# A transformer block with linear attention: a new order of the first three tiles, and inverse denominators spread in two fp32r parts

**Trace summary.** How to read it: one execution, slowest core, us unless ns; L and a number is a source line. 1 busy time by engine, 2 the same in 40 slices (tenths; PEclk the granted TensorE clock), 3 DMA queues, 4 the chain that set the end, 5 groups by cost and what they waited for, 6 DMA issues and landing times.

```text
span 248.3 us, 9618 instructions; the slowest of 8 cores (246.0 to 248.3 us)
## 1 busy us (share of the span) xinstructions
PE 217.2 (87%) x3543; PEld 173.4 (70%) x3543; DVE 188.0 (76%) x426; ACT 139.3 (56%) x285; POOL 115.2 (46%) x211
## 2 busy tenths in 40 slices
PE   7599949589996899999968999999969999999870
PEld 2278536456975778798847788897857887887760
DVE  5769679682799786778988766567997787887774
ACT  2257582077654675759536484779446635536560
POOL 4220243192095454528392335354572553855343
PEclk9979997799999999999985999999976999999997
DMA  5996000000000000000000000000000000000001
GB/s 125 296 294 219 3 1 4 3 1 0 5 0 3 23 6 3 21 5 22 7 21 3 24 4 21 4 3 24 3 24 4 26 6 20 24 4 23 21 22 44
DMA packets 7197, 8.48 MB, mean 34 GB/s; under 512 B 624, under 2 KB 6768, under 8 KB 7152
## 3 DMA queue, kind: packets, MB, share of 16 engines
q1 hardware_dynamic: 6864, 7.61, 10.2%
q10 hardware_dynamic: 288, 0.26, 0.3%
HBM read 5.77 MB, written 2.10 MB: 32 GB/s over the span
## 4 chain that ended last, share of the span: by engine, by line
PE 48%; DVE 20%; issue 13%; ACT 10%; DVEq 4%; POOL 3%; ACTq 1%; POOLq 0%
PE ps L1071 8%; PE ps L1182 7%; PE ps L1211 6%; PE ps L1222 5%; PE ps L1405 5%; PE ps L1286 3%; PE ps L1081 3%; DVEq L681 3%; PE ps L1262 3%; PE ps L1103 2%; DVE qk_sum L731 2%; PE ps L1276 2%; ACT q_par L444 2%; DVE uT L837 2%; DVE ln_stats L680 2%
## 5 line engine op out<-in xcount | busy, mean ns | idle before, releaser
L314 POOL TENSOR_TENSOR ln_ve<-ln_mv,eps_col 128x1 f32<-128x1 f32 x40 | 12.9, 322 | 84.8 <-DVE ln_mv L683 84.8
L1222 PE MATMUL ps<-w_projT,uT 128*128 128x256 f32 x240 | 32.1, 283 | 0.6 <-ACT uT L399 0.6
L1222 PEld LDWEIGHTS ps<-w_projT,uT 128*128 128x128 f32 x240 | 29.4, 188 | 2.4 <-issue 2.2
L478 ACT ACTIVATE hid_u<-ps,x_rstd 128x512 f32<-128x512 f32 x30 | 20.6, 687 | 15.5 <-PE ps L1182 15.5
L356 POOL TENSOR_TENSOR probs<-raw,causal_sub 128x512 f32<-128x512 f32 x16 | 20.9, 1308 | 16.2 <-ACT raw L399 16.2
L837 DVE TENSOR_TENSOR uT<-ps,uT 128x512 fp32r<-128x512 f32 x30 | 19.7, 687 | 8.3 <-ACT uT L399 8.1
L503 ACT ACTIVATE hid_sq<-hid_u,hid_neg_mean 128x1024 f32<-128x1024 f32 x15 | 17.3, 1154 | 11.2 <-DVE hid_neg_mean L822 11.2
L1211 PE MATMUL ps<-ident,hid_u 128*128 128x128 f32 x120 | 19.1, 299 | 4.1 <-DVE hid_u L830 3.4
L830 DVE SCALAR_TENSOR_TENSOR hid_u<-hid_u,hid_neg_mean,ln_w_rows 128x512 f32<-128x512 f32 x30 | 21.3, 748 | 1.6
L1405 PE MATMUL ps<-w_oT,oT 128*128 128x256 f32 x64 | 18.7, 419 | 4.1 <-DVE oT L976 3.9
L399 ACT ACTIVATE uT<-ps 128x512 fp32r<-128x512 f32 x30 | 17.1, 596 | 8.2 <-PE ps L1211 7.9
(11 more groups left out here) (166 smaller groups left out, 527.1 us busy)
## 6 DMA issues: line engine op xcount, KB each, us to landing
out<-out_sb SPq DMA_DIRECT2D x16, 128.0 KB, 1.7
x_all<-x SPq DMA_DIRECT2D x3, 512.0 KB, 10.6
hid_u<-w_fc_t SPq DMA_DIRECT2D x1, 1024.0 KB, 10.4
v_pad<-w_proj_t SPq DMA_DIRECT2D x1, 1024.0 KB, 14.0
k_tok<-w_kqv_t SPq DMA_DIRECT2D x3, 256.0 KB, 6.3
ln_w_rows<-ln_w SPq DMA_DIRECT2D x1, 512.0 KB, 9.6
x_all<-x ACTq DMA_DIRECT2D x2, 128.0 KB, 3.6
x_all<-x SPq DMA_DIRECT2D x2, 128.0 KB, 2.6
```

The lines of the kernel that those rows point to most:

```text
L478: sc.activation(hid_of(n)[:, half * HALF_F:(half + 1) * HALF_F], ffn_bank(n)[half], ACT.Gelu, scale=x1_rstd[:, n % 4:n % 4 + 1], accum_out ...
L1222: op = te.matmul(y_out(n), uT_of(n, i)[:, c * P:(c + 1) * P], w_projT[:, c], start=i == 0 and c == 0, stop=i == 1 and c == FC - 1)
```

**Old kernel.**

- time before, median of 3 runs: 250.34 us (250.06 to 250.39)
- the profiled execution's own time: 250.12 us
- its span on the slowest core: 248.3 us (246.0 to 248.3 on the eight)
- busy, share of the span: TensorE 87%, VectorE 76%, ScalarE 56%, GpSimd 46%
- chain that ended last: TensorE 48%, VectorE 20%, issue 13%, ScalarE 10%

**Reference program.**

```python
# attention: x is (16, 1024, 256), 16 heads of 16
q = elu(x @ Wq.T) + 1;  k = elu(x @ Wk.T) + 1;  v = x @ Wv.T
out = einsum('blhd,blhde->blhe', q, cumsum(einsum('blhd,blhe->blhde', k, v), axis=1))
denom = clip(einsum('blhd,blhd->blh', q, cumsum(k, axis=1)), 1e-6, None)
attn = (out / denom[..., None]).reshape(Bx, Lx, 256) @ Wo.T
# FFN: weights are rounded to -1, 0, 1 at half of their mean magnitude
ffn = layernorm(gelu(x @ ternary(W_fc).T), ln_w, ln_b) @ ternary(W_proj).T
# the block (LN: layer norm without weights)
x = x + LN(attention(LN(x)))
x = x + LN(FFN(LN(x)))
```

**Patch.** It touches two things. First, work of the first three tiles and ahead of them changes its place or its engine: the constants causal_sub and head_rows go to ScalarE, the clearing of v_pad to GpSimd; both cuts are made at once, early in tile 1; the rounding of w_fc goes behind the attention output oT of tile 1, that of w_proj into tile 2; the splitting of xnT goes from the end of tile 0 into tile 1; the second half of the centring, the first hidden layer and the bias go to later places in tiles 2 and 3. proj_nat has memory of its own. Second, the inverse denominators are split into a high and a low fp32r part, and `spread_den` multiplies each of the two with head_rows, now fp32r too, and adds them in PSUM. The diff, cut to its core:

```diff
-        head_rows = sb("head_rows", [P, 2, KH, P])
+        den_inv_hi = sb("den_inv_hi", [P, P], F32R)
+        den_inv_lo = sb("den_inv_lo", [P, P], F32R)
+        head_rows = sb("head_rows", [P, 2, KH, P], F32R)
...
-        proj_nat = v_pad[:, 1].rearrange("p r h c -> p (r h c)")
+        proj_nat = sb("proj_nat", [P, FC * D])[:]
...
+            pl.memset(v_pad[:, 0].rearrange("p r h c -> p (r h c)"), 0.0).then_inc(v_pad_clear, 1)
...
+                if b == 0:
+                    pl.memset(v_pad[:, 1].rearrange("p r h c -> p (r h c)"), 0.0).then_inc(v_pad_clear, 1)
...
+                    if T <= 1:
+                        inv_std("ln1", T + 1)
+                    if T == 1 or T and not after_front:
                         inv_std("ln3", T)
...
-                    if first and t == 1:
-
-                        pool.wait_ge(tern_ready, 4)
-                        pl.memset(v_pad[:, 1].rearrange("p r h c -> p (r h c)"), 0.0).then_inc(v_pad_clear, 1)
...
         @block.scalar
+            act.wait_ge(consts_ready, 1)
+            for s in range(2):
+                op = copy(causal_sub[s * SUB:(s + 1) * SUB], causal[s * SUB:(s + 1) * SUB, s * SUB:(s + 1) * SUB])
+            op.then_inc(causal_sub_ready, 1)
...
+                    op = copy(head_rows[own, i].rearrange("p a (h c) -> p a h c", c=HD),
...
-            v_out(1, bank_g1, 0, 0)
             k_tok_out(0, bank_g0, 0, 0)
...
             op.then_inc(q_par_rest, 1)
+            v_out(1, bank_g1, 0, 0)
...
+                    if T == 3:
+                        act.wait_ge(bias_spread, 1)
+                        copy(bias_rows[:], bank_s[0][:, 0:D]).then_inc(bias_ready, 1)
                     raw_out(T)
+                    if T == 2:
+                        fc_out(1)
...
                     if first and t == 0:
                         k_tok_out(1, bank_x[0], 0, 0)
                         w_o_means()
+                        abs_sums(0, fc_nat, fc_loaded, w_projT[:].rearrange("p c d -> p (c d)"))
...
                     if early:
-                        if r == 1:
-                            kq_out_exp(0, bank_g0, blk)
-                        elif r == 2:
+                        if r == 2:
                             act.wait_ge(v_pad_clear, 2)
...
                         if r == 0:
-                            abs_sums(0, fc_nat, fc_loaded, w_projT[:].rearrange("p c d -> p (c d)"))
                             act.wait_ge(abs_summed, 1)
                             abs_sums(1, proj_nat, proj_loaded, w_projT[:].rearrange("p c d -> p (c d)"))
                             xnT_out(0, bank_x[0], blk)
...
                         elif r == 1:
+                            kq_out_exp(0, bank_g0, blk)
                             kq_out_exp(1, bank_s[3], blk)
+                            kq_out_exp(2, bank_s[2], blk)
+                            kq_out_exp(3, bank_s[1], blk)
+                            keep_gelu()
                             fc_out(0)
-                            kq_out_exp(2, bank_s[2], blk)
-                            act.wait_ge(bias_summed, 1)
-                            copy(bias_pair[:], bank_s[0][0:2, 0:D]).then_inc(bias_pair_ready, 1)
-                            fc_out(1)
-                            act.wait_ge(bias_spread, 1)
-                            copy(bias_rows[:], bank_s[0][:, 0:D]).then_inc(bias_ready, 1)
-                            kq_out_exp(3, bank_x[1], blk)
-                            keep_gelu()
                         elif r == 2:
                             v_out(1, bank_s[3], blk, b)
                             k_tok_out(0, bank_s[2], blk, b)
+                            act.wait_ge(bias_summed, 1)
+                            copy(bias_pair[:], bank_s[0][0:2, 0:D]).then_inc(bias_pair_ready, 1)
...
         @block.vector
+                reached(dve, den_inv_ready, blk + 1)
+                ve_.tensor_copy(den_inv_hi[:], den_inv[:]).then_inc(den_hi_ready, 1)
+                reached(dve, den_hi_ready, blk + 1)
+                ve_.tensor_tensor(den_inv_lo[:], den_inv[:], den_inv_hi[:], ALU.subtract).then_inc(den_lo_ready, 1)
...
+            def cuts(bank):
...
+            def ternary(n, half, nat, tern):
+
+                cols = slice(half * F, (half + 1) * F)
+                below_cut = below[:] if n == 0 else tern[:, cols]
...
-            for pair in range(2):
-                first_norms(0, pair)
+            first_norms(0, 0)
+            dve.wait_ge(consts_ready, 1)
+            ve_.tensor_reduce(parity[:], headblock[:].rearrange("p (q e c) -> p e q c", e=2, c=HD)[:, :, :, 0],
+                              axis=AX.X, op=ALU.add).then_inc(consts_ready, 1)
...
+            first_norms(0, 1)
...
-            sum_k(1, 0, 0)
...
             op.then_inc(q_par_ready, 1)
+            sum_k(1, 0, 0)
             multiply_qk(0, 0)
...
                     if T == 1:
-                        cuts(0, bank_g0)
-                        ternary(0, 0, fc_nat, fc_flat)
+                        cuts(bank_g0)
+                        split_xnT(0, bank_x[0], nblk)
+                        split_xnT(1, bank_x[1], nblk)
                     if front and r == 3:
                         multiply_qk(nblk, nb)
                     if not last and T:
                         normalised("ln1", xn[:, b, r], x_all[:, TPB + t], t + 1).then_inc(xn_ready, 1)
+                    if T == 2:
+                        ternary(1, 0, proj_nat, proj_flat)
...
-                        for pair in range(2):
-                            first_normalised(1, pair)
-                        ahead_moments(0)
+                        first_normalised(1, 0)
                     if T:
                         split_x1T(T - 1)
-                    if first and t == 1:
-                        ternary(0, 1, fc_nat, fc_flat)
-                        cuts(1, bank_x[0])
                     reached(dve, num_done, T + 1)
                     reached(dve, den_rows_ready, T + 1)
                     ve_.tensor_tensor(oT[:].rearrange("p a (s t) -> p s a t", s=2),
...
                             read_kv(state_add[:], kv_out.rearrange("p s (a c) -> p s a c", a=KH), T + 2)
                         else:
                             read_kv(state[:, 1], kv_out[:, 0].rearrange("p (a c) -> p a c", a=KH), T + 2)
+                    if T == 0:
+                        first_normalised(1, 1)
+                        ahead_moments(0)
+                    if T == 1:
+                        ternary(0, 0, fc_nat, fc_flat)
...
-                    if first and t == 1:
-                        for half in range(2):
-                            ternary(1, half, proj_nat, proj_flat)
+                    if T == 1:
+                        ternary(0, 1, fc_nat, fc_flat)
+                    if T == 2:
+                        ternary(1, 1, proj_nat, proj_flat)
...
-                    if early and r == 0:
-                        split_xnT(0, bank_x[0], nblk)
-                        split_xnT(1, bank_x[1], nblk)
-                    if first and t == 0:
...
         @block.tensor
-                    pe.wait_ge(head_rows_ready, 2)
-                reached(pe, den_inv_ready, g + 1)
+                    pe.wait_ge(head_rows_ready, 1)
+                reached(pe, den_lo_ready, g + 1)
                 rows = slice(r // 2 * SUB, (r // 2 + 1) * SUB)
                 for a in range(KH):
-                    op = te.matmul(bank_g1[:, D + a * P:D + (a + 1) * P], head_rows[rows, r % 2, a],
-                                   den_inv[rows], start=True, stop=True, skip_group_check=True)
+                    for part in (den_inv_hi, den_inv_lo):
+                        op = te.matmul(bank_g1[:, D + a * P:D + (a + 1) * P], head_rows[rows, r % 2, a], part[rows],
+                                       start=part is den_inv_hi, stop=part is den_inv_lo, skip_group_check=True)
                 op.then_inc(den_spread, 1)
...
-            keep_clock(19, bank_s[0])
+            keep_clock(16, bank_s[0])
...
-                if T == 2:
-                    pe.wait_ge(bias_ready, 1)
...
+                            elif j == 1 and T == 2:
+                                pe.wait_ge(kq_halved, 8)
+                            elif j == 0 and T == 3:
+                                pe.wait_ge(bias_ready, 1)
...
+                    if T == 3:
+                        spread_bias()
...
-                    if T >= 2:
+                    if T >= 3:
                         hidden_half(0, T - 2)
                         hidden_half(1, T - 2)
+                    if T == 2:
+                        centre_fc(1)
...
-                        if r == 1:
-                            reached(pe, xnT_lo_ready, ng * KH + KH)
-                            total_abs(1, bank_x[0])
-                            pe.wait_ge(cut_step, 1)
-                            project_kq(0, bank_g0, ng)
-                        elif r == 2:
+                        if r == 2:
```

(119 more changed lines are left out.)

**Predicted.** VectorE was taken to set the end of the lead-in, TensorE to bound the steady stretch. Lead-in 4.4, fewer constants 0.3 and spread 1.0 summed to 5.7 us, so 250.3 becomes 244.6 us, range 241.5 to 248.4.

**Effect.** Change in run time: +3.2%.

The changed kernel took 258.18 us (257.41 to 259.65, 4 runs) where the kernel before took 250.37 us in the same runs (medians of 4): 1.0323 times as long, 95% interval 1.0269 to 1.0376. The forecast was 244.6 us, with a range to 248.4.

What follows compares the result with a forecast made beforehand.

Steps and rivals of the forecast that it cites:

- waits on VectorE: Lead-in: TensorE waits twice for oT, 3.9 us, and 2.4 us for x1; most of 6.3 us can go.
- the price of the spread: Steady stretch: 0.71 us a tile now, 0.52 in two parts; counted as 0.07 a tile, 1.0 us over 15 tiles.
- a clock of 0.68 in one 10 us stretch: TensorE, 40 to 50 us, restarting after waits: costs some 2 us, of which a part can go.
- The mechanism of the lead-in: Up to about 60 us: oT ahead of the rounding, x1 ahead of splitting xnT; net gain 4.4 us.
- given back in tile 2: No VectorE work vanishes; w_proj's rounding, about 4.1 us, moves into tile 2, so 2 to 4 us return there.
- the 4.7 us that the forecast gave the order: Lead-in: 4.4 us net from the new order and 0.3 us from fewer constants ahead of the first statistics.
- The rival named: Tiles 2 and 3 take back moved work; fp32r matmuls cost 1.13 us a tile, a third showing: 252 us; slower 0.09.

**Why the prediction was wrong.**

**What decided the time was left out of the sum.** The prediction of 244.6 us counted waits on VectorE and the price of the spread. It did not mention the six new matmuls on zeros, two between the first transposes and four ahead of the projections of k and q, though the change contains them. They are the main cause of the measured time. With them the changed kernel took 1.032 of the time before, and all eight cores fell to the lower clock in every execution. Without these six alone it took 0.990 where no core fell (in 3 of 7 executions two did), a difference of 4.2% or about 10.5 us. The kernel before with nothing but the changed groups of zeros took 1.037. They fill TensorE's gaps ahead of the first projections in part, all eight cores start these at 2.4 GHz, where six of the eight had started at 1.2, and at about 18 to 20 us the granted clock falls to 0.81 and doesn't come back to full until about 180 us. From 80 to 130 us TensorE is busy for 49.8 of 50 us, so there the lower clock goes straight into the time.

**The clock was counted as a gain alone.** The prediction took a clock of 0.68 in one 10 us stretch as a cost that fewer waits would give back. With the zeros of before, that cost hardly went: from 40 to 60 us the clock was 0.86 as a mean of the eight cores, and 0.84 in the kernel before. And a half clock can be worth having: in the profiled execution of the kernel before at least one core of each pair of neighbours began the first projections at half clock, for about 4 us or more, and none had the lower clock of 160 us. In the eight traces, looked at core by core, 0.81 came to a pair of neighbouring cores when both had projected at full clock from 12 to 18 us (0.98 to 1.00), and to no pair with one such core. In a trace without the six matmuls, cores 0 and 1 by chance both did: their spans were 256.4 and 256.5 us, those of the other six 243.8 to 245.2. That the six bring the lower clock is shown by leaving them out; that it takes both cores of a pair is read from the traces and not tested.

Of this the Trainium skill has a rule, in TensorE: Matmul & The Clock Gate, Part 1: a limit of peak current takes a whole die to 13/16 of the clock once a third core on it runs dense matmuls, and holds it while the load lasts. The level agrees, 13/16 being 0.8125 and the rows showing 0.81. The rest differs here: all eight cores of the kernel before run at 1.00 from 80 to 100 us, 96 to 97% busy; two cores of a die can have 0.81 while the other two have 1.00; and it ended at about 180 us with TensorE still fully busy. The measurement decides.

**The mechanism of the lead-in was right, its size was not.** The forecast let oT of tile 1 pass the rounding of the first FFN weight, and that came about: it started 8.0 us sooner (37.65 for 45.64 us) and TensorE's waits for oT fell from 3.9 to 0.4 us, while 2.8 us of new waits came in. It took 2 to 4 us of the gain as given back in tile 2 and kept 4.4. With the old zeros, at the old clock, 8.0 us of lead at the x1 of tile 1 were 2.0 us one tile later: 6 us were given back. The rounding that moved into tile 2 was the named part, and about 1.5 us went where its second half lies; the larger part, 4.5 us, was not foreseen: VectorE waits 6.5 us, where it was 2.8, for the first hidden layer, which now stands behind the centring and the projection of v, and TensorE ran those at a granted clock of 0.50. Even without the six matmuls the whole change gave 2.4 us (0.990), not 5.7. How much the new order would give alone is not settled: two times of it, 249.46 and 250.04 us, give no interval; the median of the eight cores' spans was about 2.8 us shorter than before, below the 4.7 us that the forecast gave the order.

**The spread in two parts was a cost, not a gain of 1.0 us.** On TensorE it was near the estimate: 0.66 us a tile instead of 0.71. The term missed VectorE: splitting the inverse in two adds 0.73 us between the reciprocal and the next operation at the head of each block of four tiles, and there VectorE is on the path to x1. Alone in the kernel before, the two-part spread cost 0.75% (0.45 to 1.05), about 1.9 us; how much of it those heads make is not shown.

**The rival named was right in one half, and neither half was the cause.** It had the kernel slower, at 252 us, by the moved rounding and the bias coming back in full and by narrow fp32r matmuls of 0.28 us each. The first came near: 6 of 8 us came back, and TensorE now waits 1.4 us for the bias. The second did not: 0.27 us is what a row gives as length of one, but four overlap to 0.66 us.

**What to carry to other kernels.**

Read every filler matmul of a diff as a possible change of the clock, and look at the granted clock by core before any engine's waits: here a lower clock under unchanged work cost more than any wait. A warm TensorE at the start was not free in this kernel, whose cores all begin dense work at the same moment; a few microseconds at half clock there can be the cheaper choice, and leaving out single fillers tells it. When work is moved off a path, follow the gain to the next two meeting points: here 8 us at one tile were 2 at the next.

**What the runs showed of the hardware.**

The granted clock has a third value, 0.81, between 0.50 and 1.00. In these traces it came to neighbouring cores (0 and 1, 2 and 3, 4 and 5, 6 and 7) as pairs, when both ran the same dense projections at full clock from 12 to 18 us, and lasted until about 180 us. Full clock on one of two gave no such fall, and neither did 20 us at 1.00 and 96 to 97% busy later on, on all eight cores. Over a whole execution such cores have mean clocks of 0.79 to 0.87, the others 0.93 to 0.98, and in 71 executions none stood low without the other of its pair. Why it ended at about 180 us, and what the two cores share, no run here tells. While it lasts the clock can still fall to 0.50 or so after a wait of TensorE: 0.50 from 51 to 54 us in the changed kernel.
